# Attention output projection as three float32r products of halves split on GpSimd

## What was changed

The heads OT of each tile and the output weight are split on GpSimd into a part rounded to float32r and the remainder. The projection is three float32r products into one PSUM group: low times high, high times low, high times high. The weight is split once, and TensorE waits for that ahead of the first batch. GpSimd's loop now takes the heads' split first, then the expert weight's split, then the residual addition, which used to be first. The new buffers lie over ones that are used only after the attention.

```diff
--- before.py
+++ after.py
@@ -153,6 +153,10 @@
         tile_at = sb("tile_at", [P, MT], i32)
         pad_row = sb("pad_row", [P, 1, 2 * ROW])
 
+        OT_hi = sb_over("logit_d", "OT_hi", [P, 2, D], f32r)
+        OT_lo = sb_over("logit_e", "OT_lo", [P, 2, D], f32r)
+        wout_hi = sb_over("chosen", "wout_hi", [P, D], f32r)
+        wout_lo = sb_over("seen", "wout_lo", [P, D], f32r)
         sg = PT[:, 0, :].rearrange("p (a h) -> p a h", a=2)
         hT = sb_over("Qx", "hT", [P, NC, T])
 
@@ -202,6 +206,7 @@
         s_done, max_done, shifted = sem("s_done"), sem("max_done"), sem("shifted")
         exp_done, pt_done, pv_done = sem("exp_done"), sem("pt_done"), sem("pv_done")
         rden_done, on_done, ot_done = sem("rden_done"), sem("on_done"), sem("ot_done")
+        wout_split, ot_high_done, ot_low_done = sem("wout_split"), sem("ot_high_done"), sem("ot_low_done")
         op_done, proj_ready = sem("op_done"), sem("proj_ready")
         xb_done, res_done, st2_done = sem("xb_done"), sem("res_done"), sem("st2_done")
 
@@ -405,6 +410,16 @@
                 xb = x_all[:, n * TPB : (n + 1) * TPB, :]
                 pool.tensor_tensor(xb, xb, attn_bias[:, :, :].to_broadcast([P, TPB, D]), ALU.add).then_inc(xb_done, 1)
 
+            def split_heads(g):
+                pool.wait_ge(ot_done, g + 1)
+                if g >= 2:
+                    pool.wait_ge(op_done, g - 1)
+                pool.tensor_copy(OT_hi[:, g % 2, :], OT[:, g % 2, :]).then_inc(ot_high_done, 1)
+                pool.wait_ge(ot_high_done, g + 1)
+                pool.tensor_tensor(
+                    OT_lo[:, g % 2, :], OT[:, g % 2, :], OT_hi[:, g % 2, :].bitcast(f32), ALU.subtract
+                ).then_inc(ot_low_done, 1)
+
             def residual(g):
                 pool.wait_ge(proj_ready, g + 1)
                 pool.wait_ge(xb_done, g // TPB + 1)
@@ -440,18 +455,26 @@
                     split_high(e, hi, whole, weights_split)
 
             normalise(1)
+            pool.wait_ge(wout_in, 16)
+            pool.tensor_copy(wout_hi[:, :], wout_sb[:, :]).then_inc(wout_split, 1)
+            pool.wait_ge(wout_split, 1)
+            pool.tensor_tensor(wout_lo[:, :], wout_sb[:, :], wout_hi[:, :].bitcast(f32), ALU.subtract).then_inc(
+                wout_split, 1
+            )
             pool.wait_ge(bias_ready, 1)
             add_bias(0)
             normalise(2)
             add_bias(1)
             for g in range(NT - 1):
                 b, k = divmod(g, TPB)
+                split_heads(g)
+                split(g // 2, g % 2 == 1)
                 residual(g)
-                split(g // 2, g % 2 == 1)
                 if k == 2 and b + 3 < B:
                     normalise(b + 3)
                 if k == 3 and b + 2 < B:
                     add_bias(b + 2)
+            split_heads(NT - 1)
             split((NT - 1) // 2, True)
 
             def normalise_rows(b):
@@ -1169,10 +1192,11 @@
                 last.then_inc(pv_done, 1)
 
             def project(b, k):
-                pe.wait_ge(ot_done, b * TPB + (k + 1))
-                mm(psO[:, k % 2, OPC : OPC + D], OT[:, k % 2, :], wout_sb[:, :], start=True, stop=True).then_inc(
-                    op_done, 1
-                )
+                pe.wait_ge(ot_low_done, b * TPB + (k + 1))
+                o = psO[:, k % 2, OPC : OPC + D]
+                mm(o, OT_lo[:, k % 2, :], wout_hi[:, :], start=True, stop=False)
+                mm(o, OT_hi[:, k % 2, :], wout_lo[:, :], start=False, stop=False)
+                mm(o, OT_hi[:, k % 2, :], wout_hi[:, :], start=False, stop=True).then_inc(op_done, 1)
 
             def keep_warm(bank, n):
 
@@ -1237,6 +1261,7 @@
                 for k in range(TPB):
                     step(b, k, odd, edge=edge)
 
+            pe.wait_ge(wout_split, 2)
             batch(0, 0, edge="first")
             with pe.Fori(1, B - 3, 2) as b:
                 batch(b, 1)
```

## The program it belongs to

```python
def _L0_attn_ref(x, W_qkv, b_qkv, W_out, b_out):
    qkv = x @ W_qkv + b_qkv
    ...
    scores = jnp.einsum('bnid,bnjd->bnij', q, k) / math.sqrt(HD)
    ...
    attn = jax.nn.softmax(scores, axis=-1)
    out = jnp.einsum('bnij,bnjd->bnid', attn, v)
    out = jnp.transpose(out, (0, 2, 1, 3)).reshape(b, t, h)
    return out @ W_out + b_out
...
x = x + _L0_attn_ref(_layernorm(x), ...)
x = x + _L0_ffn_ref(_layernorm(x), ...)
```

## The kernel as it stood

| what | value |
| --- | --- |
| time, median of 3 (lowest to highest) | 397.21 us (392.24 to 397.62) |
| the profiled execution | 396.99 us, span 395.3 us |
| PE, DVE, ACT, POOL busy | 340.3, 236.1, 175.7, 169.7 us |
| attention loop | about 30 to 162 us of the span |
| L1173 (projection) in one tile | 2 passes, next instruction's load 0.22 us later |
| L420 cast of 128x512 on GpSimd | 0.61 us |
| L426 subtraction of 128x512 on GpSimd | 1.28 us |
| L406 bias addition on GpSimd | 1.29 us |
| PE's first instruction of the loop, start | 30.21 us |
| GpSimd, normalise(1), end | 30.81 us |
| mean granted clock of TensorE | 0.932 |

### One profiled run, no edit

The page is one execution under the profiler, slowest core; times in us unless marked ns, Lnnn a source line. Parts: engine busy times, 40 slices in busy tenths (PEclk is TensorE's granted clock), DMA queues, the critical chain, the costliest instruction groups (busy, mean ns, idle before and its releaser), DMA issues.

```text
span 395.3 us, 13174 instructions
## 1 busy us (share of the span) xinstructions
PE 340.3 (86%) x4971; PEld 267.1 (68%) x4972; DVE 236.1 (60%) x582; ACT 175.7 (44%) x307; POOL 169.7 (43%) x221
## 2 busy tenths in 40 slices
PE   6568999959999986379999999598899998999980
PEld 6345565636555554259988888586788897989860
DVE  5935888947888889639578333224445453545430
ACT  1636767526665744046352222104354544554530
POOL 6562468434845434620003777733232322333320
PEclk9688999969999999559999999969999999999997
DMA  8952132232455421000000122313222222222200
GB/s 211 349 193 55 43 86 74 59 92 83 132 154 155 124 84 34 2 0 2 1 2 14 68 106 100 107 52 82 56 71 69 69 72 55 61 71 64 67 4 0
DMA packets 40770, 30.84 MB, mean 78 GB/s; under 512 B 5757, under 2 KB 37121, under 8 KB 40722
## 3 DMA queue, kind: packets, MB, share of 16 engines
q1 hardware_dynamic: 37120, 23.44, 21.7%
q0 software_dynamic: 2912, 6.43, 4.5%
q10 hardware_dynamic: 690, 0.26, 0.4%
HBM read 13.85 MB, written 12.15 MB: 66 GB/s over the span
## 4 chain that ended last, share of the span: by engine, by line
PE 43%; POOL 22%; issue 18%; SPq 7%; DVE 5%; DMA 3%; ACT 1%; POOLq 0%; DVEq 0%; ACTq 0%
PE psB L1378 9%; POOL sorted_rows L470 6%; PE psO L1393 5%; PE psS L1360 5%; PE psS L1361 5%; PE psS L1362 5%; POOL xn L398 4%; SPq L266 3%; SPq L268 2%; POOL sorted_rows L477 2%; PE psS L1288 2%; POOL gate_lo L426 2%; PE psO L1265 2%; PE psO L1298 2%; PE psS L1290 2%
## 5 line engine op out<-in xcount | busy, mean ns | idle before, releaser
L502 POOL DMA_INDIRECT out<-y,tok_u x39 | 38.3, 983 | 79.7 <-DVE y L1057 79.7
L1072 DVE SCALAR_TENSOR_TENSOR Pr<-psS,xs,PT 128x256 f32<-128x256 f32 x78 | 34.2, 480 | 48.9 <-PE psS L1362 37.8
L753 DVE TENSOR_REDUCE row_max<-psS 128x16 fp32r<-128x1024 f32 x32 | 39.2, 1224 | 20.2 <-PE psS L1135 19.6
L1378 PEld LDWEIGHTS psB<-down_sb,Pr 128*128 128x128 f32 x312 | 40.6, 191 | 8.9 <-issue 5.9
L1378 PE MATMUL psB<-down_sb,Pr 128*128 x312 | 41.5, 276 | 4.4 <-issue 3.6
L789 DVE STREAM_TRANSPOSE PT<-Pr 128x1024 f32<-128x1024 f32 x32 | 39.5, 1235 | 5.2 <-ACT Pr L574 5.2
L412 POOL TENSOR_TENSOR rows<-rows,proj 128x128 f32<-128x128 f32 x31 | 14.1, 455 | 66.1 <-ACT proj L580 66.1
L891 DVE TENSOR_TENSOR hT<-psS,PT 128x512 f32<-128x512 f32 x32 | 22.4, 699 | 32.7 <-PE psO L1298 21.9
L643 ACT ACTIVATE PT<-psS 128x512 f32<-128x512 f32 x32 | 19.1, 598 | 49.8 <-PE psS L1290 41.6
L477 POOL DMA_INDIRECT sorted_rows<-rows,half_pos_u x16 | 15.6, 975 | 52.8 <-DVE pos_u L974 43.4
L1135 PE MATMUL psS<-Kx,Qx 64*32 64x256 f32 x1024 | 37.3, 399 | 0.7 <-issue 0.7
(11 more groups left out here) (175 smaller groups left out, 747.3 us busy)
## 6 DMA issues: line engine op xcount, KB each, us to landing
sorted_rows<-pad_row SPq DMA_DIRECT2D x13, 396.0 KB, 3.9
VD<-V SPq DMA_DIRECT2D x120, 36.0 KB, 2.3
xs<-sorted_rows SPq DMA_DIRECT2D x39, 66.0 KB, 2.0
base<-sorted_rows SPq DMA_DIRECT2D x39, 64.0 KB, 1.8
rows<-in_L_attn_x SPq DMA_DIRECT2D x8, 256.0 KB, 6.1
gate_sb<-in_L_ffn_w_gate SPq DMA_DIRECT2D x1, 1792.0 KB, 9.8
up_sb<-in_L_ffn_w_up SPq DMA_DIRECT2D x1, 1792.0 KB, 13.9
down_sb<-in_L_ffn_w_down SPq DMA_DIRECT2D x7, 256.0 KB
```

What stands on the lines that cost most here:

```text
L502: pool.indirect_dma_start(out=out_list, out_offset=bass.IndirectOffsetOnAxis(tok_u[:, r : r + 1], 0), in_=y[:, r, :], in_offset=None, boun ...
L753: nc.vector.tensor_reduce(row_max[:, k % 2, :], s, AX.X, ALU.max).then_inc(max_done, 1)
L1072: nc.vector.scalar_tensor_tensor(out=hs[:, r % 2, h], in0=psS[:, r % 2, h], scalar=xs[:, q, GATE : GATE + 1], in1=sg[:, r % 2, h], op0=ALU ...
L1378: last = mm(psB[:, 0:D], hsT[:, r % 2, c * P : (c + 1) * P], down_flat[:, bass.ds(at[r - 2] + c * D, D)], start=(c == 0), stop=(c == NC - 1),)
```

## Measured

Change in run time: +1.6%.

The changed kernel takes 401.74 us (median of 10 runs, 398.79 to 404.16), the kernel before 395.92 us beside it: ratio 1.0158, 95% interval 1.0111 to 1.0204. It is slower by 1.6%, 5.8 us by the medians. The interval ends only just above 2%, so a loss of over 2%, to which the forecast gave a chance of 0.86, is not quite ruled out but unlikely. The forecast was 412 us with a range of 404 to 421.

A forecast was written before the change was run, and what follows sets the result against it. The prediction took the attention loop to be tied to both VectorE and in-order TensorE. Its terms, 9.5 + 7 + 1.4 - 2 = 16 us, gave 413 us; it predicted 412 us, range 404 to 421.

The forecast's parts named there:

- the cost put down in every one of the 32 tiles: Attention loop: handoff over GpSimd and longer product together cost 0.3 us a tile, 9 to 10 us over 32 tiles.
- Three rounded products: TensorE, each attention tile: three products with three weight loads replace one two-pass float32 product, 0.1 to 0.4 us more.
- The handoff over GpSimd: Between heads' transpose and projection: GpSimd cast and subtraction, with handoffs about 0.85 us, just the room there is.
- The heads' split behind the normalisation and the bias addition: GpSimd's in-order queue: 0.7 us more five times behind normalisation, about 0.7 us six times behind bias addition, together 7 us.
- The start: Ahead of the attention loop TensorE waits for the weight's split, behind normalise(1): 1 us.
- the end: At the kernel's end the change costs 0.4 us.
- What is hidden: Late stretch where the queue of the SP transfers sets the pace: hides about 2 us of the cost.
- counter-case: Attention loop: products cost no more, wait for the maximum hides the handoff, single waits stay: 401 us; within 2% given 0.13.

## Looking back

### Why the forecast of 412 us was too high

The direction and the places were right, the largest size was not: the terms came to 16 us over a kernel of about 397 us, and 5.8 came, 401.74 against 395.92 us (1.58%, interval 1.11 to 2.04%). The step that failed is the cost put down in every one of the 32 tiles, 9.5 us, for the handoff over GpSimd and the longer product. The main cause of the loss is GpSimd's queue, in which the split of some tiles stands behind long work. With the halves made and waited for but one float32 product put back, the kernel was still 1.16% slower (0.73 to 1.58%), 4.6 us. The third pass on TensorE, added alone to the kernel before, cost 0.41% (0.08 to 0.75%), 1.6 us. The two add up to the whole; that they do so to 0.01% is luck, given these intervals. That the cost sits in the tiles behind GpSimd's long work is read from the paces of single tiles in the traces. Moving the split ahead of that work took it off these tiles, but the time fell by no more than its uncertainty, so this half of the cause rests on the traces.

- **Three rounded products, forecast at 0.1 to 0.4 us more in each tile.** It is 0.11 us: a pass of 128 columns with its own weight load takes 0.11 us, the float32 product has two of them and the new form three. The lower bound was true. In tiles where TensorE waits for the normalisation anyway the added pass is hidden (4.36 us for the tile with it and without). The mean granted clock was 0.932 in both profiles.
- **The handoff over GpSimd, 0.85 us between transpose and projection.** It was counted with the product as 0.3 us in each of 32 tiles, 9.5 us in all. This is the term that failed most. The handoff measured 0.89 us to the end of the subtraction (96.10 to 96.99), nearly as forecast, and for the most part fits into the time in which TensorE still weighs the values: the projection starts at 97.16, right behind them. In the tightest of the tiles without other GpSimd work it starts 0.11 us later than before (0.95 instead of 0.84 us behind the transpose, with the split and one float32 product), and even so the pace is 3.62 us, that of the kernel before. What is left of the 9.5 us is the added pass, at most 0.11 us times 31, 3.4 us; added alone it cost 1.6. Only in the last tiles of the loop is the handoff itself seen: there the projection starts 0.94 to 1.00 us behind the transpose instead of 0.05 to 0.36, and the last step takes 2.71 or 2.72 us in the four kernels with the split and 2.24 to 2.38 in the three without.
- **The heads' split behind the normalisation and the bias addition, forecast at 0.7 us each, 7 us.** Five and six times 0.7 would have been 7.7. The place was right: TensorE waited 1.64 us for the split behind the 3.13 us of normalisation and 0.41 us behind the addition. With the split and one float32 product the step from the fourth tile to the first took 3.69 us (3.61 before), the one after it 4.86 (4.36 before) and the next 4.19 (3.74 before), so 1.0 us a batch instead of 1.4, and 5.6 us over the loop by the same steps. Splitting the next heads between the row blocks and ahead of the bias addition took 0.7 us a batch off this, while the kernel's time fell only from 1.58% to 1.35% over the kernel before, within the uncertainty.
- **The start, forecast at 1 us, and the end at 0.4 us.** GpSimd had the weight's halves ready at 27.3 us, before TensorE began the loop at 30.4, so the start cost 0.2 us (30.38 against 30.21). The forecast put the weight's split behind a normalisation that ended at 30.81 and called it normalise(1), as the table of the profile before does. It was normalise(2), and the split stands ahead of that one. At the end the row normalisation starts 2.4 us behind the last heads' transpose, 2.0 before. These are the 0.4 us of the forecast, but they do not reach the end: from that transpose on, the two profiled executions take 233.2 us with the change and 233.3 before.
- **What is hidden, forecast at 2 us.** The traces bear this out. From the undisturbed tiles the loop should lose 3.5 us in the five batches with a normalisation, 2.9 behind the six bias additions and 1.7 in the 15 other tiles, 8.1 us together, and 5.8 came. In a late stretch of 15 tiles (14 to 29) the SP queue sets the pace of the kernel before: it waits for the engines for 0.2 us only, and the change costs 1.6 us. With the 13 writes of padding rows taken out from between its transfers the kernel before became 0.64% faster (0.32 to 0.96%), the changed one did not, and in the same 15 tiles the change cost 3.7 us. That is 2.1 us hidden. The whole cost of the change was then 7.8 us, near the 8.1 of the tiles, though the intervals of the times alone would allow no difference. What stays open is the place where TensorE's loop turns. Two tiles take 11.7 to 14.2 us there in the seven traces. TensorE stands idle first, for nothing that the profile shows; where its granted clock then stayed at 1.00 the two tiles took 11.7 us, and where it fell, to 0.50, they took 12.7 to 14.2. No run isolated why.

The forecast's counter-case was 401 us: the three products cost no more than the two passes, the wait for the maximum hides the handoff, and only single waits stay. It comes within 1 us of the result, and half of it held. The handoff was hidden in nearly all tiles and the single waits made most of the loss, but the products were not free. So the nearness of 401 to 401.74 is in part luck.

So the forecast failed by adding latencies. It priced 0.85 us of handoff against a gap of 0.84 us, called that just the room there is, and still put down 0.3 us in every tile. The gap's owner was TensorE's values, and apart from the last tiles of the loop only those paid in which GpSimd was busy at the wrong time.

### What to carry to other kernels

A new step between producer and consumer cost next to nothing here where it was no longer than the work that the consumer's queue still had ahead of it. Read that gap tile by tile, and look for the few tiles in which the engine that makes the step is inside a long block: here 3.13 us of normalisation and 1.29 us of bias addition once a batch made the greater part of the loss, and the last tiles, with nothing left in the queue, paid for the step itself. Then multiply the loss only over those tiles where no other resource, here the SP queue, sets the pace. When an engine in order takes over a step with a deadline, its long blocks can be cut or put behind that step, and what they themselves must deliver comes later by its length. Here this took 0.7 us a batch off the pace of the tiles, and no gain clear of the uncertainty off the time.

### What the hardware showed that was not expected

A matrix product of 128 columns with a weight load of its own took 0.11 us at full granted clock, whether it was a rounded product or one of the two passes of a float32 product; the rounded products of 512 columns behind the attention stand 0.23 us apart by the same reckoning (in the profile before, around 195 us). A third pass was thus the whole price of the new form on TensorE: 0.33 us instead of 0.22.

At 512 columns it is the other way round. In the kernel before with its padding writes last, at a granted clock of 1.00 and with TensorE busy throughout, the chain gives 0.86 us to a float32 product of 512 columns in two passes and 0.43 us to the shift, two rounded products of 512 columns (start us, us, what):

```profile
126.17 0.86 PE psA L1099 x2
127.03 0.43 PE psS L1145 x2
```

Three rounded products 0.23 us apart make 0.69 us, less than the 0.86 of the float32 product. So a float32 pass took about twice the time of a rounded product at 512 columns and the same at 128. This is an estimate from these rows; no run here exchanged the two forms at 512 columns.

GpSimd's cast of 128x128 took 0.29 us where that of 128x512 takes 0.61 us: a quarter of the size for half of the time.
